# Attention and feed-forward in one Trainium2 kernel: tokens kept on chip, attention head by head

## The chip, the cores and the metric

The kernel runs on the 8 NeuronCores of one Trainium2 chip. Each core takes one of the 8 sequences (4096 tokens of 1024 channels) and shares nothing with the others. The metric is the device time of the slowest core in microseconds (us). Names: TensorE (PE) multiplies matrices, VectorE (DVE), ScalarE (ACT) and GpSimd (POOL) work element by element, SyncE (SP) issues transfers.

## The reference

For each sequence, with `xn = layernorm(x)`:

```python
q, k, v = split(xn @ Wqkv)                       # 8 heads of 128
pos   = s - [0, 1, 2, 4, ..., 4096]              # offsets; pos < 0 is masked out
tele  = softmax(q . k[pos] / sqrt(128)) @ v[pos]
conv  = causal depthwise convolution of v, 7 taps per channel
fq, fk = elu(q) + 1, elu(k) + 1
low   = fq @ (fk^T v) / (fq . sum(fk) + 1e-6)
h     = (tele + conv + low) @ Wo
xr, xk = mix(xn, xn one token earlier; mu_r), mix(...; mu_k)
ffn   = sigmoid(xr @ Wr) * (relu(xk @ Wk)^2 @ Wv)
y     = x + (xn + h) + ffn
```

## The kernel before, in words

All engines follow programs written out by hand (`sync_prog`, `pool_prog`, `tensor_prog`, `scalar_prog`, `vector_prog`), tied by semaphores; each engine, and SyncE's and GpSimd's issuing of transfers, goes strictly through its own list.

**Phase A** (8 stages of 512 tokens, `for st in range(NST)` with 24 groups of 8 products of 512 columns): tokens are normalised, transposed (L449) and projected (L494) to v, k, q for all heads. ScalarE copies results out of PSUM, the accumulators of the products (L692 to L697). VectorE makes the convolution of v: seven products by a tap's weight (`tap`, L828, on VectorE) and six additions (L850). q, k, v, the convolution and the normalised tokens are stored to internal memory (`q_sp`, `k_sp`, `v_sp`, `cv_sp`, `xn_sp`). `fk^T v` sums up in PSUM (L475).

**Phase B** (32 tiles of 128 tokens, 8 slots each; `NG` slots, the table `PLACES` says which large group stands in which slot): attention of one tile takes all 8 heads. An offset of 128 or more is a whole tile away, so for tiles 2, 4, 8 and 16 back a full 128x128 block of scores is made (L540), of which the mask keeps only the diagonal; offsets 0 to 128 need two blocks (L535). So a late tile has six score blocks and six value products (L558) a head; exponents on ScalarE (L750), masks on VectorE (L933). Low-rank part: L569, L974 to L983. Beside it stand the feed-forward's groups in four kinds, K, R, V (`Wk`, `Wr`, `Wv`) and W (`Wo`), L614. The residual tile `b_x` (three buffers) is loaded (L295), scaled (L782), added to the gate's product (L1006, L1010) and to W's output (L1016), and stored by GpSimd (L438). ReLU is L721, its square L425, tanh (for the sigmoid) L768. The token-shift tiles `b_X` and `b_XS` are loaded from `xn_sp` once a stage (L304, L305), in SyncE's queue as soon as the mix before has used them.

Of the kernel before, what the change touches and what calls it, by code (L numbers as in the profile page):

```python
# [17 lines left out]
CB = 12.0  # L18
SCL = float(1.0 / np.sqrt(128.0))
FAR = (2, 4, 8, 16)  # L20


def masks_np():
    m = np.zeros((2, 128, 128), np.uint16)
    for o in (0, 1, 2, 4, 8, 16, 32, 64, 128):
        for i in range(128):
            p = i - o
            if p >= 0:
                m[0, p, i] = 0xFFFF
            else:  # L30
                m[1, p + 128, i] = 0xFFFF
    eye = np.eye(128, dtype=np.uint16) * np.uint16(0xFFFF)
    far = np.concatenate([eye] * 4, axis=1)
    near = np.concatenate([m[0], m[1], m[0], m[1]], axis=1)
    return np.ascontiguousarray(np.concatenate([far, near, far], axis=1))


def n_far(r):
    return sum(1 for m in FAR if r - m >= 0)


def far_slot(r, m):
    c = r - m
    return c % 6 if m <= 4 else (6 + r % 2 if m == 8 else 8 + r % 2)
# [3 lines left out]
PLACES = {1: ("K", 0), 2: ("K", 1), 3: ("K", 2), 4: ("K", 3), 5: ("K", 4), 6: ("K", 5), 9: ("K", 6), 10: ("K", 7),  # L48
# [5 lines left out]
NG = 32 * NST + 9  # L54


def dense_at(g):
    st, p = g // 32, PLACES[g % 32] if g % 32 in PLACES else None
    if p is None:
        return None  # L60
    if p[0] == "K":
        return ("K", st, p[1]) if 1 <= st < NST else None
    r = 4 * st + p[1]
    if p[0] != "W" and st >= NST:
        return None
# [3 lines left out]
def low_at(g):
    r, o = (g - 5) // 8, (g - 5) % 8  # L70
    return (r, o // 2) if o in (0, 2, 4) and 0 <= r < NT else None


def ht_at(g):
    return (g - 13) // 8 if g >= 13 and (g - 13) % 8 == 0 and (g - 13) // 8 < NT else None


def ring_users():

    where, freed = {}, []  # L80
    for b in range(8):
        where[("K", 0, b)] = len(freed)
        freed.append(("ac_k", b + 1))
    for g in range(NG):
        d = dense_at(g)
        if d is not None:
            where[d] = len(freed)
            freed.append({"K": ("ac_k", 8 * d[1] + d[2] + 1), "R": ("ac_r", 2 * d[1] + d[2] + 1),
                          "V": ("dv_v", 2 * d[1] + d[2] + 1), "W": ("dv_w", 2 * d[1] + d[2] + 1)}[d[0]])
        lo = low_at(g)  # L90
        if lo is not None:
            where[("L",) + lo] = len(freed)
            freed.append(("dv_lo", 3 * lo[0] + lo[1] + 1))
        t = ht_at(g)
        if t is not None:
            where[("T", t)] = len(freed)
            freed.append(("dv_ht", t + 1))
    return where, freed


def score_units():

    order = {}
    for u in range(4 * NT):
        r = u // 4
        for kind in (0, 1, 2):
            if kind == 1 or n_far(r) > 0:
                order[(u, kind)] = len(order)
    return order
# [976 lines left out]
```

## Time and profile before

| | |
|---|---|
| median of 3 runs | 1228.2 us (1222.93 to 1229.67) |
| span of the profiled execution, slowest core | 1230.0 us |
| spans of the 8 cores | 1186.0 to 1230.0 us |
| TensorE, VectorE, ScalarE, GpSimd busy | 85%, 72%, 52%, 13% |
| moved by transfers | 180.5 MB |

A profiled execution has no other time than its span; the time of a run is that of the slowest core, so 1230.0 is to be read beside 1228.2. Busy shares are averages over stages with different bounds.

### The profile page before, as it was taken

What the parts mean: (1) busy time and instruction counts of PE and PEld (TensorE: products, weight loads), DVE (VectorE), ACT (ScalarE), POOL (GpSimd) and SP (SyncE); (2) the same over time, 40 slices, a digit from 0 to 9 for tenths busy, and PEclk for the clock granted to TensorE, in tenths of its full rate; (3) what the DMA queues carried; (4) which work ended last, traced back from release to release, by engine and by line L of the source; (5) the groups of instructions that cost most, each with busy time, mean ns of one, the idle gap of its engine ahead of it and who ended that gap; (6) DMA issues with size and microseconds to landing.
All of it is one profiled execution on the core that took longest, in us unless ns stands there. A gap on an engine that the chain in (4) does not pass through costs nothing.

```text
span 1230.0 us, 24458 instructions; the slowest of 8 cores (1186.0 to 1230.0 us)
## 1 busy us (share of the span) xinstructions
PE 1039.8 (85%) x7557; PEld 600.2 (49%) x7696; DVE 888.3 (72%) x1721; ACT 645.2 (52%) x1044; POOL 159.7 (13%) x180
## 2 busy tenths in 40 slices
PE   0299888797989899829889899898989999899996
PEld 0144445354545455415445555555555555555553
DVE  1087757566685868827978887888788888788774
ACT  2276656665757656404445455455554554555551
POOL 1011111101112010400210210200300301201100
PEclk9999898999989999869999999999999999999998
DMA  9948778666364475872344354553743834735330
GB/s 165 187 95 187 165 160 179 130 155 120 121 122 159 65 184 137 210 174 82 125 147 141 119 171 138 143 176 113 210 161 112 248 131 131 239 113 177 134 112 35
DMA packets 80747, 180.53 MB, mean 147 GB/s; under 512 B 7792, under 2 KB 24176, under 8 KB 80624
## 3 DMA queue, kind: packets, MB, share of 16 engines
q1 hardware_dynamic: 57712, 105.49, 28.2%
q0 software_dynamic: 22912, 73.47, 26.6%
q8 instruction: 68, 1.11, 0.4%
q14 instruction: 55, 0.45, 0.1%
HBM read 134.84 MB, written 58.79 MB: 157 GB/s over the span
## 4 chain that ended last, share of the span: by engine, by line
PE 46%; DMA 18%; DVE 17%; issue 11%; ACT 5%; SPq 1%; DVEq 1%; another core or an unknown queue 0%; ACTq 0%; POOL 0%; POOLq 0%
PE PS L614 18%; PE PS L494 17%; DMA a_x<-x 8%; DMA b_XS<-xn_sp 7%; PE PS L558 3%; DVE b_xr L893 2%; ACT b_e L750 2%; PE PS L475 2%; DMA s_mask<-mask_t 2%; PE PS L540 2%; DVE b_x L1016 2%; PE PS L458 1%; PE PS L535 1%; DVE b_r L1006 1%; DVE b_e L933 1%
## 5 line engine op out<-in xcount | busy, mean ns | idle before, releaser
L494 PE MATMUL PS<-a_xf,a_wq 128*128 128x512 bf16 x1489 | 344.1, 381 | 5.6 <-ACT a_xf L652 1.4
L750 ACT ACTIVATE b_e<-PS,s_con 128x512 bf16<-128x512 f32 (+1 forms) x368 | 219.7, 632 | 190.0 <-PE PS L540 156.1
L494 PEld LDWEIGHTS PS<-a_xf,a_wq 128*128 128x128 bf16 x1536 | 147.5, 99 | 164.9 <-issue 7.5
L614 PE MATMUL PS<-s_wv,b_ka 128*128 128x512 bf16 x487 | 120.7, 389 | 44.0 <-DVE b_r L1006 37.1
L614 PE MATMUL PS<-b_xk,s_wk 128*128 128x512 bf16 x493 | 116.5, 379 | 16.9 <-DVE b_x L1016 13.1
L614 PE MATMUL PS<-b_wo,b_hf 128*128 128x512 bf16 x490 | 119.6, 387 | 10.4 <-DVE b_hf L1037 9.8
L614 PE MATMUL PS<-s_wr,b_xr 128*128 128x512 bf16 x486 | 117.3, 382 | 4.8 <-DVE b_x L1016 2.0
L850 DVE TENSOR_TENSOR a_cv<-a_cv,a_tmp 128x2048 bf16<-128x2048 bf16 x96 | 117.0, 1219 | 3.1 <-DVE a_cv L850 3.1
L828 DVE TENSOR_SCALAR a_tmp<-a_vh,s_cw 128x512 bf16<-128x512 bf16 x384 | 110.3, 354 | 6.1
L558 PE MATMUL PS<-b_vc,b_e 128*128 128x129 bf16 x1288 | 95.0, 221 | 2.5 <-DVE b_e L940 2.4
L805 DVE TENSOR_SCALAR s_mean<-s_sum 128x2 f32<-128x2 f32 x16 | 3.1, 192 | 128.8 <-ACT a_junk L648 128.8
L438 POOL DMA_DIRECT2D y<-b_x x32 | 18.1, 565 | 579.3 <-DVE b_x L1016 532.8
L614 PEld LDWEIGHTS PS<-s_wv,b_ka 128*128 128x128 bf16 x512 | 47.7, 99 | 92.8 <-issue 49.4
L540 PEld LDWEIGHTS PS<-b_q,b_kc 128*128 128x128 bf16 x784 | 63.3, 98 | 55.1 <-issue 0.7
L721 ACT ACTIVATE b_ka<-PS 128x512 bf16<-128x512 f32 x64 | 38.2, 597 | 89.0 <-PE PS L614 88.9
L540 PE MATMUL PS<-b_q,b_kc 128*128 128x128 bf16 x784 | 82.9, 219 | 0.9
L933 DVE TENSOR_TENSOR b_e<-b_e,s_mask 128x1536 uint16<-128x1536 uint16 x64 | 70.4, 1101 | 17.8 <-ACT b_e L750 17.5
L768 ACT ACTIVATE b_r<-PS 128x512 f32<-128x512 f32 x64 | 38.3, 598 | 83.2 <-PE PS L614 61.5
L425 POOL TENSOR_TENSOR b_ka<-b_ka 128x512 bf16<-128x512 bf16 x64 | 75.0, 1176 | 47.5 <-ACT b_ka L721 47.2
L558 PEld LDWEIGHTS PS<-b_vc,b_e 128*128 128x128 bf16 x1288 | 78.6, 98 | 2.8 <-issue 2.6
L614 PEld LDWEIGHTS PS<-b_xk,s_wk 128*128 128x128 bf16 x512 | 47.0, 97 | 65.4 <-issue 18.0
L614 PEld LDWEIGHTS PS<-b_wo,b_hf 128*128 128x128 bf16 x512 | 47.7, 99 | 61.4 <-issue 17.0
(82 smaller groups left out, 1499.1 us busy)
## 6 DMA issues: line engine op xcount, KB each, us to landing
b_vc<-v_sp SPq DMA_DIRECT2D x72, 258.0 KB, 4.5
b_kc<-k_sp SPq DMA_DIRECT2D x72, 256.0 KB, 3.7
a_x<-x SPq DMA_DIRECT2D x32, 512.0 KB, 10.5
b_x<-x SPq DMA_DIRECT2D x32, 512.0 KB, 5.7
y<-b_x POOLq DMA_DIRECT2D x32, 512.0 KB, 2.9
v_sp<-a_vt POOLq DMA_DIRECT2D x8, 1032.0 KB, 7.1
xn_sp<-a_xf POOLq DMA_DIRECT2D x8, 1024.0 KB, 17.7
k_sp<-a_k POOLq DMA_DIRECT2D x8, 1024.0 KB, 9.0
```

What stands on the lines that cost most here:

```text
L425: e.tensor_tensor(b_ka[:, b, :], b_ka[:, b, :], b_ka[:, b, :], ALU.mult).then_inc(SM["po_ka"], 1)
L475: last = e.matmul(bank(5 + h // 3, 129 * (h % 3), 129 * (h % 3) + 129), a_fkt[:, j, h, :], a_vt[:, j, h, :], start=(st == 0 and h % 3 == 0 ...
L494: last = e.matmul(bank(n % 3), a_wq[:, kc, 128 * m:128 * (m + 1)], a_xf[st % 2][:, kc, :], start=(kc == 0), stop=(kc == 7), skip_group_che ...
L540: last = e.matmul(bank(b, 128 * i, 128 * i + 128), b_kc[:, far_slot(r, FAR[i]), h, :], b_q[:, r % 4, h, :], start=True, stop=True, skip_gr ...
L558: last = e.matmul(out, b_e[:, u % 3, c:c + 128], b_vc[:, slot, h, :], start=(i == 0), stop=(i == len(cols) - 1), skip_group_check=True)
L614: last = e.matmul(bank(n % 3), lhs, rhs, start=(kc == 0), stop=(kc == 7), skip_group_check=True)
L721: e.activation(b_ka[:, b, :], bank(n % 3), AF.Relu, scale=float(np.sqrt(0.5))).then_inc(SM["ac_k"], 1)
L750: e.activation(dst, src, AF.Exp, bias=s_con[:, 0:1], scale=SCL).then_inc(SM["ac_e"], 1)
L768: e.activation(b_r[:, 512 * d[2]:512 * d[2] + 512], bank(n % 3), AF.Tanh, scale=0.5).then_inc(SM["ac_r"], 1)
L828: inst = e.tensor_scalar(out[:, :, i, :], src, s_cw[:, h, j:j + 1], None, ALU.mult)
L850: inst = e.tensor_tensor(acc, acc, a_tmp[:, j % 2], ALU.add)
L933: e.tensor_tensor(eb, eb, s_mask[:], ALU.bitwise_and).then_inc(SM["dv_m"], 1)
```

## The change

What it does, in the order of the program:

1. **Start.** `xnT` holds all 4096 normalised tokens, transposed, in SBUF (64 KB a partition); `xn_sp`, `q_sp`, `k_sp`, `cv_sp` are gone. Statistics come from `bn_stats` on VectorE. While tokens arrive, v, k and q of head 0 and k of head 1 are projected (`P0`).
2. **Attention by head.** For each head 48 slots (54 for the last): the next head's v, k, q are projected, half a group a slot. Offsets 32 to 4096 lie in the same residue mod 32, so the 128 tokens of one residue form a group and one 128x128 block of scores serves all of them (`far_scores`, `far_values`; columns 32 apart in `kT`, `qT`). Their weighted values, unnormalised and with the sum of the weights beside them, go to memory (`f_sp`) and come back in windows of 112 queries (`fW`, 4144 pieces of 129 bf16 numbers, 258 B; `vW` likewise). Offsets 0 to 16 come from windows of 112 queries with 128 keys (`near_scores`, `near_values`), where an identity product first brings in `fW`. Head h's result is transposed and stored to `ht_sp`, its v to `vt_sp`.
3. **Feed-forward by stage** (8 stages of 32 groups, eight PSUM banks, no attention beside). The convolution for stage st+1 is made in stage st: the product by a tap's weight on ScalarE (`taps`, 14 blocks of 4 instructions), the addition on VectorE (`conv_add`). The token-shift mix is a tensor_scalar and a tensor_tensor over four channels' blocks in place of one scalar_tensor_tensor. `b_x` has two buffers.

```diff
+def ffn_at(st, f):
+    if f < 8:
+        return ("FK", st, f) if st > 0 else None
+    k, j, b = FFO[f - 8]
+    return ("F" + k, 4 * st + j, b)
...
+        def store_f(h):
+            e.wait_ge(SM["ac_fe"], FCH * (h + 1))
+            e.dma_start(out=f_sp[h, 0:S, :].rearrange("(i b) c -> i b c", b=NGR), in_=fP[:]).then_inc(SM["d_fs"], 16)
+
+        def load_fw(h):
+            e.wait_ge(SM["d_fs"], 16 * (h + 1))
+            if h > 0:
+                e.wait_ge(SM["pe_w"], WN[("NW", h - 1, NCH - 1)] + 1)
+            e.dma_start(out=fW[0:112], in_=f_sp[h].rearrange("(j p) c -> p j c", p=WQ)).then_inc(SM["d_fw"], 16)
...
+        def load_vF(st):
+            if st > 0:
+                e.wait_ge(SM["ac_cp"], 14 * st)
+            e.dma_start(out=vF[:], in_=vt_sp[:, :, 512 * st:512 * st + 520].rearrange("h p c -> p h c")).then_inc(SM["d_vF"], 16)
...
+        def load_xx(r):
+            if r >= 2:
+                e.wait_ge(SM["d_y%d" % (r % 2)], 16 * (r // 2))
+            e.dma_start(out=b_x[:, r % 2, :], in_=x_d[128 * r:128 * (r + 1), :]).then_inc(SM["d_xx%d" % (r % 2)], 16)
...
+        for st in range(NST):
+            if st > 0 and st + 1 < NST:
+                load_xs(st + 1)
+            if st + 1 < NST:
+                load_vF(st + 1)
+                if st > 0:
+                    load_hF(st + 1)
+            for r in range(4 * st + 2, min(4 * st + 6, NT)):
+                load_xx(r)
...
+        def near_values(h, c):
+            b = w_bank(("NW", h, c))
+            e.wait_ge(SM["dv_mn"], NCH * h + c + 1)
+            if c == 0:
+                e.wait_ge(SM["d_vwa"], 16 * (h + 1))
+                e.wait_ge(SM["d_vwb"], 16 * (h + 1))
+                e.wait_ge(SM["d_fw"], 16 * (h + 1))
...
+        def taps(st, i):
...
+            for h in range(4 * q, 4 * q + 4):
+                last = e.activation(tmp[:, i % 2, h % 4, :], vF[:, h, 2 + j:514 + j], AF.Copy, scale=s_cw[:, h, j:j + 1])
+            last.then_inc(SM["ac_cp"], 1)
...
+        for i in range(14):
+            taps(0, i)
+        for st in range(NST):
+            for f in range(32):
+                d = ffn_at(st, f)
+                if d is not None and d[0] == "FK":
+                    relu_k(st, f)
+                if d is not None and d[0] == "FR":
+                    tanh_r(d[1], d[2])
+                    if d[2] == 1:
+                        xx(d[1])
+                if st + 1 < NST and f % 2 == 0 and 2 <= f < 30:
+                    taps(st + 1, f // 2 - 1)
```

The order moves at three places. **SyncE's queue around a token-shift load**, before (`b_kc`, `b_vc`: keys and values, `b_q`: queries, `b_cv`: convolution, of one tile):

```order
L295 DMA b_x<-x 128x1024 [waits d_y0]
L286 DMA b_cv<-cv_sp 128x1024 [waits dv_ht,d_scva,d_scvb]
L304 DMA b_X<-xn_sp 128x8x512 [waits dv_xr,d_sxn]
L305 DMA b_XS<-xn_sp 128x8x512
L264 DMA b_kc<-k_sp 128x1024 [waits pe_pv,d_sk]
```

and in the change, from the third x load of one feed-forward stage to the first of the next (`xs0`: the shifted tokens, `vF`: v for the convolution, `xnT<-ht_sp`: the head results):

```order
L417 DMA b_x_92<-x 128x1024 [waits d_y0]
L417 DMA b_x_92<-x 128x1024 [waits d_y1]
L400 DMA xs0_82<-xnT_57 128x8x512 [waits pe_d]
L405 DMA vF_91<-vt_sp 128x8x520 [waits ac_cp]
L412 DMA xnT_57<-ht_sp 128x8x512 [waits dv_mx,d_hta,d_htb]
L417 DMA b_x_92<-x 128x1024 [waits d_y0]
```

The once-a-stage loads stood behind an x load that waits for a store three tiles back; now they stand behind one that waits for the store of a stage's last tile, and the convolution's v is among them. **ScalarE at the start of a feed-forward stage** in the change (L819: ReLU, L849: products by a tap's weight, L830: tanh, L835: the scaled residual); before, the products stood on VectorE:

```order
L819 ACTIVATE ka<-PS 128x512 x3
L849 ACTIVATE sl_84<-vF,s_cw 128x512 x4
L819 ACTIVATE ka<-PS 128x512 x2
L849 ACTIVATE sl_84<-vF,s_cw 128x512 x4
L819 ACTIVATE ka<-PS 128x512 x2
L849 ACTIVATE sl_84<-vF,s_cw 128x512 x4
L819 ACTIVATE ka<-PS 128x512
L830 ACTIVATE b_r<-PS 128x512
L849 ACTIVATE sl_84<-vF,s_cw 128x512 x4
L830 ACTIVATE b_r<-PS 128x512
L835 ACTIVATE b_x<-b_x,s_nmr,s_one 128x1024
```

Five of the eight ReLUs of a stage now stand behind such products. **TensorE in a head's slots 21 to 23** in the change (L581: projection, L634: low rank, L642: near scores, L592: transposes of v, L654: the identity product, L657: near values):

```order
L581 MATMUL PS<-xnT,wq_58 128x512 x4
L634 MATMUL PS<-kvb,fqT 128x129 [waits dv_lo,dv_kvb,dv_fq]
L642 MATMUL PS<-qT_69,kT_68 128x128 [waits ac_en]
L642 MATMUL PS<-qT_69,kT_68 128x128 x2
L581 MATMUL PS<-xnT,wq_58 128x512 [waits ac_d]
L581 MATMUL PS<-xnT,wq_58 128x512 x3
L592 MATMUL PS<-s_id,vT 128x128 [waits ac_tv,ac_d]
L592 MATMUL PS<-s_id,vT 128x128 x7
L581 MATMUL PS<-xnT,wq_58 128x512 x4
L654 MATMUL PS<-fW,s_id 128x387 [waits dv_lo,dv_mn,d_vwa,d_vwb,d_fw]
L657 MATMUL PS<-vW,eb 128x129 x3
```

Everything that TensorE has left in the head stands behind the identity product, which waits for three loads.

## Rows read from the trace of the kernel before

**Rows 1.** The page: span, and busy time (share) x instructions of each engine.
```profile
span 1230.0 us, 24458 instructions; the slowest of 8 cores (1186.0 to 1230.0 us)
...
PE 1039.8 (85%) x7557; PEld 600.2 (49%) x7696; DVE 888.3 (72%) x1721; ACT 645.2 (52%) x1044; POOL 159.7 (13%) x180
```

**Rows 2.** Stretches: length, busy of PE, PEld, DVE, ACT, POOL, clock, DMA share, GB/s.
```profile
150.00:200.00 50.00, 42.46 (x260) 23.46 (x264) 30.28 (x72) 30.09 (x51) 6.58 (x8) 0.93 0.73 146
...
500.00:549.00 49.00, 23.68 (x156) 13.22 (x156) 23.34 (x37) 12.84 (x22) 12.67 (x11) 0.77 0.96 214
...
900.00:1000.00 100.00, 93.14 (x791) 57.64 (x803) 83.98 (x141) 54.67 (x84) 12.33 (x13) 1.00 0.48 155
```

**Rows 3.** The chain of waits, 440 to 500 us: start, length, what.
```profile
445.46 10.74 PE PS L494 x49
...
457.07 0.45 PE PS L467 x8
457.51 1.73 PE PS L494 x8
...
467.49 1.82 PE PS L475 x32
```

**Rows 4.** Groups by shape: busy us, mean ns of one; idle before.
```profile
L850 DVE TENSOR_TENSOR a_cv<-a_cv,a_tmp 128x2048 bf16<-128x2048 bf16 x96 | 117.0, 1219 | 3.1 <-DVE a_cv L850 3.1
...
L425 POOL TENSOR_TENSOR b_ka<-b_ka 128x512 bf16<-128x512 bf16 x64 | 75.0, 1176 | 47.5 <-ACT b_ka L721 47.2
...
L1016 DVE TENSOR_TENSOR b_x<-b_x,PS 128x512 f32<-128x512 f32 x64 | 43.7, 683 | 34.6 <-PE PS L614 32.5 <-remote 2.1
...
L1027 DVE TENSOR_TENSOR b_t<-b_t,b_t 128x1024 bf16<-128x1024 bf16 x32 | 25.0, 780 | 5.5 <-DVE b_t L964 5.5
L818 DVE TENSOR_SCALAR a_xnb<-a_x,s_mean,s_rstd 128x1024 bf16<-128x1024 f32 x32 | 24.5, 808 | 20.1 <-POOL s_rstd L358 18.3 <-DVE a_fk L865 1.8
...
L988 DVE TENSOR_SCALAR b_eq<-b_eq 128x1024 bf16<-128x1024 bf16 x32 | 13.7, 428 | 2.4 <-ACT b_eq L756 2.4
```

**Rows 5.** The chain of waits at the start.
```profile
5.74 21.45 DMA s_mask<-mask_t
```

**Rows 6.** The timeline of VectorE, the low-rank part of three heads.
```profile
1052.22 0.15 DVE L974 TENSOR_SCALAR s_rz<-PS 128x3 f32<-128x3 f32 x1
...
1052.47 0.18 DVE L976 RECIPROCAL s_rz<-s_rz 128x3 f32<-128x3 f32 x1
...
1052.82 0.56 DVE L983 TENSOR_TENSOR b_t<-PS,s_rz 128x384 bf16<-128x384 f32 x1 [0.17 <-DVE s_rz L976]
```

**Rows 7.** Transfers: median us to landing; b_x alone; all packets of 1055 to 1070 us.
```profile
b_x<-x SPq DMA_DIRECT2D x32, 512.0 KB, 5.7
y<-b_x POOLq DMA_DIRECT2D x32, 512.0 KB, 2.9
v_sp<-a_vt POOLq DMA_DIRECT2D x8, 1032.0 KB, 7.1
...
b_X<-xn_sp SPq DMA_DIRECT2D x8, 1024.0 KB, 9.8
b_XS<-xn_sp SPq DMA_DIRECT2D x8, 1024.0 KB, 14.0
...
DMA to landing us min/median/max: 3.9/5.7/11.9
...
DMA packets 2920, 3.94 MB, mean 262 GB/s; under 512 B 118, under 2 KB 2166, under 8 KB 2918
```

**Rows 8.** ScalarE: two instructions of its timeline, then two groups as in rows 4.
```profile
245.29 0.61 ACT L694 ACTIVATE a_fk<-PS 128x512 bf16<-128x512 f32 x1
245.78 0.59 ACT L695 CAST a_k<-PS 128x512 bf16<-128x512 f32 x1
...
L782 ACT ACTIVATE b_x<-b_x,s_nmr,s_one 128x1024 f32<-128x1024 f32 x32 | 39.9, 1248 | 0.0
...
L648 ACT ACTIVATE a_junk<-a_x 128x1024 bf16<-128x1024 f32 x32 | 33.4, 1043 | 0.0
```

More of the change, by code:

```diff
@@ L19 @@
 SCL = float(1.0 / np.sqrt(128.0))
-FAR = (2, 4, 8, 16)
-def masks_np():
[L24 to L35, printed above, removed]
@@ L69, in low_at @@
[L69 to L98, printed above, removed]
@@ L101, in score_units, with nwin, ngrp, wrows @@
[L101 to L109, printed above, removed]
+WQ, NWIN, NCH = 112, 37, 13
+NGR, FCH = 32, 11
+PADT = 4160
+XW = 4098
+EB = 8
+def nwin(c):
+    return min(3, NWIN - 3 * c)
+def ngrp(c):
+    return min(3, NGR - 3 * c)
+def wrows(c):
+    return 64 if c == NCH - 1 else WQ
+def masks_np():
+    near0, near, far = (np.zeros((128, 128), np.uint16) for _ in range(3))
+    for i in range(128):
+        for o in (0, 1, 2, 4, 8, 16):
+            p = i + 16 - o
+            if 0 <= p < 128:
+                near[p, i] = 0xFFFF
+                if p >= 16:
+                    near0[p, i] = 0xFFFF
+        for o in (1, 2, 4, 8, 16, 32, 64):
+            if i - o >= 0:
+                far[i - o, i] = 0xFFFF
+    return np.ascontiguousarray(np.concatenate([near0, near, near, near, far, far, far], axis=1))
@@ L423, in square @@
         def square(st, b):
             e.wait_ge(SM["ac_k"], 8 * st + b + 1)
[L425 removed]
+            e.tensor_tensor(ka[:, b, :], ka[:, b, :], ka[:, b, :], ALU.mult).then_inc(SM["po_ka"], 1)
         for b in range(8):
             square(0, b)
[L429 to L438 removed]
+        e.wait_ge(SM["pe_a"], AN[("NS", H - 1, NCH - 1)] + 1)
@@ new lines, in pool_prog @@
+        e.dma_start(out=wv[:], in_=wvt_d).then_inc(SM["d_wv"], 16)
+        e.wait_ge(SM["pe_w"], WN[("NW", H - 1, NCH - 1)] + 1)
+        e.dma_start(out=wo[:], in_=wo_d).then_inc(SM["d_wo"], 16)
+        for st in range(NST):
+            for f in range(32):
+                d = ffn_at(st, f)
+                if d is None:
+                    continue
+                if d[0] == "FK":
+                    square(st, f)
+                if d[0] == "FW" and d[2] == 1:
+                    r = d[1]
+                    e.wait_ge(SM["dv_w"], 2 * r + 2)
+                    e.dma_start(out=y_d[128 * r:128 * (r + 1), :], in_=b_x[:, r % 2, :]).then_inc(SM["d_y%d" % (r % 2)], 16)
@@ new lines, in mix_r @@
+        def mix_r(st, q):
+            dd, b = d_of(st), xs[st % 2]
+            for h in range(4 * q, 4 * q + 4):
+                inst = e.tensor_scalar(dd[:, h, :], dd[:, h, :], s_mur[:, h:h + 1], None, ALU.mult)
+            if q == 0:
+                e.wait_ge(SM["dv_xk"], st + 1)
+            n = own(inst)
+            after(n)
+            inst = e.tensor_tensor(b[:, 4 * q:4 * q + 4, :], b[:, 4 * q:4 * q + 4, :], dd[:, 4 * q:4 * q + 4, :], ALU.add)
+            if q == 0:
+                own(inst)
+            else:
+                inst.then_inc(SM["dv_xr"], 1)
+                e.wait_ge(SM["dv_xr"], st + 1)
+                e.tensor_copy(s_rd[:, 39:40], s_con[:, 0:1]).then_inc(SM["dv_mx"], 1)
@@ new lines, in out_add @@
+        def out_add(r, b):
+            n = DN[("FW", r, b)]
+            hf = slice(512 * b, 512 * b + 512)
+            e.wait_ge(SM["dv_y1"], r + 1)
+            e.wait_ge(SM["pe_d"], n + 1)
+            e.tensor_tensor(b_x[:, r % 2, hf], b_x[:, r % 2, hf], bank(dbank(n)), ALU.add).then_inc(SM["dv_w"], 1)
+        mixn = [0]
+        e.wait_ge(SM["d_c"], 96)
+        stats(0)
+        for r in range(NT):
+            if r + 1 < NT:
+                stats(r + 1)
+            norm(r)
+            if r in (12, 20, 28):
+                fk_elu(0, (r - 12) // 8)
```

1597 lines of the change are left out of this document (788 added, 809 removed), and 5 rows, old and new, of the table PLACES.

## The prediction

> **What bounds the kernel now.** I read the page first [rows 1]: the span is 1230.0 us, that of a profiled execution beside a median of 1228.2 us over three runs, so the two agree and every sum below is made against 1230. TensorE is busy 85% of it, VectorE 72%. The stretches [rows 2] show where TensorE is not the bound: the projections run at 42.5 of 50 us with a clock of 0.93, the joint between the two phases (500 to 549) at 23.7 of 49 us with the queues at 0.96, and the late second phase at 93 of 100 us. So before is TensorE-bound except at start and joint, and its many small products matter. The chain of waits [rows 3] gives the price of a product when they follow each other: 10.74 us for 49 of 512 columns, 1.73 us for a group of 8 (0.216 us each), 0.45 us for 8 transposes and 1.82 us for 32 of 129 columns, so 0.057 us for a small one. A late tile of 128 tokens has 64 large and 112 small products, 20.2 us by these prices; 791 recorded products in 100 us [rows 2], a few per cent of records being lost, are 4.6 tiles or 21.5 us each. I take 6 to 7% for switching.
>
> **TensorE's own gain.** Large products stay 3584. Small ones fall from 4112 (scores 1288, values 1288, six kinds of 256) to 2720 (six kinds of 256, four of 296), and 104 identity products of 387 columns (0.165 us each by the same price a column) are new: 1392 x 0.057 - 17 = 62 us less. The joint between the two phases goes as well, 25 us of idle time [rows 2]. If nothing took their place, after would be near 1143.
>
> **Front part.** VectorE now makes the statistics from f32 rows itself. No row shows that operation: per 512 columns it lies between half of the normalisation, 0.40, and an f32 addition, 0.68 [rows 4]; I take 0.6, the nearer kind. A tile costs 2 x 0.6 + 0.33 for two small steps + 0.2 for gaps + 0.81 + 0.1 = 2.7 us (2.3 to 2.9). It starts once the mask has landed: 21 us behind 6 MB before [rows 5], on a queue of its own now, so 15 (8 to 27). 15 + 32 x 2.7 + 5 for the key features + 8 for the last tile's way through = 114 us. The next query projection with its transposes is 18 us of TensorE: 134 in all.
>
> **One head.** A middle head has 24 groups x 1.725 = 41.4, 308 small products x 0.057 = 17.6 and 13 x 0.165 = 2.1: 61 us, with switching 65.4. VectorE beside it: low-rank parts 1.16 us each (from the first to the end of the third row of [rows 6]), near outputs 1.4 (reciprocal, product, addition and two gaps), mask and transposed copy 0.33 each by the 0.78 for 1024 [rows 4], 12.3 of each; 11 far masks; the two feature maps 8 x (0.43 + 0.43 + 0.17 + 0.78) = 14.5: 59 us. ScalarE has some 50. So a middle head is TensorE's, just; head 0 (8 groups) and head 7 (8 groups, and 13 us of token shift) are VectorE's, near 60 and 66.
>
> **The wait in a head.** The far values of a head go out to memory and come back by windows: the store waits for slot 15's copy, the load for the store, and the near values of slot 23 wait for the load, with all of TensorE behind them. Seven slots of 1.36 us less ScalarE's lag are 8.5 us of cover. The store is 1 MB in large pieces: 5 us, between y's 2.9 for half of it and v's 7.1 [rows 7]. The load is 4144 pieces of 258 B, 259 an engine. No row shows such pieces; the nearest stretch [rows 7] moved 2920 packets in 15 us, 82 ns for one of mostly 1024 B. A piece costs between a quarter of that (bytes decide) and all of it: 5 to 21 us, and I take 10, nearer the low end since bytes fell to a quarter, with 2 for the way. 5 + 10 - 8.5 = 7 us of stall (2 to 20). After a stall the clock is granted lower; 0.93 of 50 us in the projections [rows 2] is 3.5 us a stage, I take 2.5. A middle head is 65.4 + 7 + 2.5 = 75, head 0 67, head 7 70: 134 + 67 + 450 + 70 = 721 us. The Trainium skill (DMA: Bandwidth & Descriptors, How a descriptor splits into AXI transactions, and Why small descriptors are slow) counts 32 B beats on 256 B lines and some 3 cycles a packet; by it a piece off its line is an estimated 20 cycles or 24 ns, the load 6 us and the sum 32 us lower. No run here shows it yet.
>
> **The feed-forward's stages: the loads' place in SyncE's queue.** This decides. ScalarE now makes the convolution's products for stage st+1 in stage st (56 a stage), the first at slot 2, ahead of the fourth to eighth ReLU in its order. They wait for vF. SyncE issues vF(st+1) (its order stands in the section on the change) behind the last x load of stage st-1, and that load waits for the store of y two tiles back, the last tile of stage st-1. So no stage's vF can leave before the stage ahead has ended; nothing hides it. I follow one stage from the moment vF lands. A product costs 0.55 us: ScalarE's 512-column copies start 0.49 us apart, and scale and bias by pointer add 0.2 at 1024 (1.25 against 1.04) [rows 8]. (1) Three blocks of products and five ReLUs are 3 x 2.2 + 2.5 = 9.1, the last square on GpSimd 1.2 [rows 4]: at 10.3 the value groups may start. (2) Eight groups, 13.8: first output product at 24.1. VectorE stands in a shift step and adds: 26.5. (3) There are two x buffers now for three: y goes out in 2.9, the next x comes in 4.5 (at least 3.9, mostly 5.7) [rows 7]: 34, where ScalarE has stood 4 us. (4) Two blocks, tanh, the next output's addition, the same 7.4 again: 47.4, a second stand of 5. (5) 1.25, two blocks, the last convolution step 1.22 and three additions of 0.68: 57.7. (6) y 2.9, then x, xs and vF, 2.6 MB in order: b_X and b_XS, 2.1 MB, took 14 beside as much other traffic [rows 7], so 12. The period is 57.7 + 15 = 73 us where TensorE has 55.2. Bounds: with free products, TensorE from 10.3 over 22 groups is 48.5, + 0.7 + 2.9 + 9 = 61; with 0.62 a product and 17 for the loads 84.
>
> Stage 0 is worse. Its 56 products stand after head 7 alone, with 8 MB of weights and 5 MB of tiles in the queues (214 GB/s in such a stretch [rows 2]): 15 us until they can start in earnest, 31 us of them, then vF(1) 8 us, then 55. So the feed-forward takes 15 + 31 + 8 + 55 + 6 x 15 + 6 x 57.7 + 50 (the last, without products) + 3 = 598. VectorE's 14 additions of 1.22 and two shifts (45 us a stage) are covered by the 73; without the late load they would still fit 55.
>
> **Sum.** 721 + 598 = 1319; since two engines lag at the same time in places I already rounded up, I give 1315 us. By the Trainium skill (ScalarE: Activation LUTs, Rules for kernel authors), 0.3 us + 0.83 ns a column for a call, a product would be an estimated 0.72 and the sum some 70 us higher. The trace speaks against it: 512 columns start every 0.49 us.
>
> **Rivals.** (A) On the other side: the queues are short. vF needs 9 us instead of 12, the 258 B pieces arrive within the cover, products cost 0.5: stages of 65, heads of 67 without clock loss. 134 + 62 + 6 x 67.5 + 66 = 667, feed-forward 5 + 28 + 7 + 50 + 6 x 12 + 6 x 52 + 48 + 3 = 525: 1192. It decides below 1222, so if stages are under 68 and the stall under 2 together. For it: b_x has landed in 3.9, and 262 GB/s moved while b_X came; against it: both waits must shrink together. Chance 0.12. (B) The small pieces cost what packets of 1024 B do: stall 20 a head, 1315 + 8 x 13 = 1420. For it: no row shows a piece getting cheaper by size; against: 1024 B packets may be held by bytes. Chance 0.15. (C) ScalarE is the bound: 0.62 a product, 1315 + 8 x 4 = 1347, inside the main case's range. Chance 0.15, within the forecast's sign. (D) The change does not do what it says, the scores not fewer: excluded by the order of instructions; but the gain may be smaller as TensorE waits for the two-bank ping-pong of scores, exponent and mask in heads 0 and 7: + 20. Chance 0.03.
>
> **How the numbers follow.** Main case 0.55 (1240 to 1380), with C 0.70; B 0.15; D 0.03; A 0.12. An independent spread of the bounds (stage -12 to +11 six times, stall -5 to +13 eight times, front -13 to +16, heads -18 to +18), added as squares with the stage and stall bounds each moving as one, gives -100 and +125; the range 1220 to 1400 leaves out A's greater part and B's upper end. A measurement of this kernel can tell some 0.5% (6 us) from no change: faster by more 0.12 (A), within it 0.03 (the lowest edge of the main case), slower 0.85 (all else).
>
> **What would show it.** Right: in stages 1 to 6 ScalarE waits for vF's landing, about 15 us after the last y; TensorE idle 18 us a stage of some 73; the identity products of slot 23 wait for fW once a head; the x copies on ScalarE wait for x's landing twice a stage; TensorE busy under 1000 us; small products fewer. Wrong: stages of 56 to 60 us with no wait on vF, or a chain that runs through VectorE or TensorE within heads. Then A, or a bound I have not seen, holds.

## The result and the profile after

The changed kernel takes 1622.7 us (median of 4 runs, 1618.87 to 1650.76) beside 1228.9 (4 runs) for the kernel before on the same chip: a ratio of 1.322 (1.317 to 1.327). In some runs, the 1650.76 among them, the cores of one die show a lower granted clock and the run is longer; ratios leave such runs out. Forecast were 1315, with a range of 1220 to 1400. The sign and the two waits named are there; the size is not: 308 us are missing.

The page of the kernel after, as [rows 1], with the costliest groups and the loads' times from issue to landing:

```profile
span 1622.1 us, 21962 instructions; the slowest of 8 cores (1590.9 to 1622.1 us)
...
PE 1071.2 (66%) x6291; PEld 559.3 (34%) x6408; DVE 793.2 (49%) x1762; ACT 783.3 (48%) x1241; POOL 140.9 (9%) x155
...
L849 ACT ACTIVATE sl<-vF,s_cw 128x512 bf16<-128x512 bf16 x448 | 282.2, 711 | 230.6 <-DMA vF<-vt_sp 221.5
...
L581 PE MATMUL PS<-wv,ka 128*128 128x512 bf16 x503 | 130.6, 415 | 182.5 <-POOL ka L494 175.3
...
L654 PE MATMUL PS<-fW,s_id 128*128 128x387 bf16 (+1 forms) x104 | 36.6, 352 | 95.0 <-DMA fW<-f_sp 94.9
...
L615 PE MATMUL PS<-qT,kT 128*128 128x128 bf16 x256 | 70.2, 390 | 29.0 <-DVE hT L1011 22.5
...
fW<-f_sp SPq DMA_DIRECT2D x8, 1044.1 KB, 10.0
vF<-vt_sp SPq DMA_DIRECT2D x8, 1040.0 KB, 19.8
...
f_sp<-fP SPq DMA_DIRECT2D x8, 1032.0 KB, 9.2
```

TensorE's 85% became 66%, and no engine is nearer a bound. Read the idle times at the right: TensorE's 175.3 us before the products with `Wv`, which the gate waits for (GpSimd's square, behind a late ReLU), are one and the same wait as ScalarE's 221.5 for vF; they must not be added. TensorE is also busy longer, 1071.2 for 1039.8, though a sixth of its matrix instructions has gone.

The timeline of one change of stages, one of six alike (start, length, engine, what; in brackets the idle time before):

```profile
1117.87 0.53 POOL L512 DMA_DIRECT2D y<-b_x  x1 [12.82 <-DVE b_x L1077]
1120.32 0.53 POOL L512 DMA_DIRECT2D y<-b_x  x1 [1.92 <-DVE b_x L1077]
1120.79 3.03 SPq L417 DMA_DIRECT2D b_x<-x  x2
...
1123.91 0.61 SPq L400 DMA_DIRECT2D xs<-xnT  x1
1124.61 0.62 SPq L405 DMA_DIRECT2D vF<-vt_sp  x1
1125.42 2.73 SPq L412 DMA_DIRECT2D xnT<-ht_sp  x1
1142.52 2.56 ACT L849 ACTIVATE sl<-vF,s_cw 128x512 bf16<-128x512 bf16 x4 [23.84 <-DMA vF<-vt_sp]
...
1154.27 5.80 PE L581 MATMUL PS<-wv,ka 128*128 128x512 bf16 x16 [26.88 <-POOL ka L494]
```

The order is the forecast's: last y, then x, xs, vF, hF (`xnT<-ht_sp`, the head results); ScalarE stands 23.8 us, TensorE 26.9. Stretches of the same core, first a head's run and its wait, then a stage's wait and its run (length, busy of PE, PEld, DVE, ACT, POOL, clock, DMA share, GB/s, as [rows 2]):

```profile
371.00:442.00 71.00, 61.40 (x435) 35.52 (x441) 40.89 (x125) 40.08 (x66) 0.53 (x1) 0.98 0.27 59
442.00:460.00 18.00, 8.43 (x69) 5.11 (x69) 5.35 (x21) 6.05 (x9) 0.00 (x0) 0.88 0.89 176
1124.00:1143.00 19.00, 3.38 (x16) 1.36 (x14) 0.00 (x0) 0.48 (x1) 0.00 (x0) 0.70 1.00 183
1143.00:1212.00 69.00, 55.11 (x241) 24.56 (x247) 42.81 (x56) 46.70 (x76) 12.25 (x12) 0.89 0.17 61
```

And the steps of the chain of waits that answer to the forecast's terms: the far values of heads 2 and 3, the fW of head 7, the store of the last head result at the joint, and vF of stages 1, 2 and 7.

```profile
352.59 7.50 DMA f_sp<-fP
360.22 10.08 DMA fW<-f_sp
...
441.83 8.53 DMA f_sp<-fP
450.48 9.88 DMA fW<-f_sp
...
815.86 22.66 DMA fW<-f_sp
885.55 27.84 DMA ht_sp<-hT
...
950.38 21.76 DMA vF<-vt_sp
1038.37 17.27 DMA vF<-vt_sp
...
1487.69 16.24 DMA vF<-vt_sp
```

Laid beside the forecast's clock (its sum of 1319), with the landings of fW and vF as marks (those inside a head are placed by its slots, good to some 10 us):

| stretch | forecast | measured | more |
|---|---|---|---|
| six head periods, fW of head 0 to fW of head 6 | 6 x 75 | 545 (6 x 90.8) | 95 |
| fW of head 6 to fW of head 7 | 75 | 101 | 26 |
| from there to vF(1) landed | 92 | 134 | 42 |
| start and head 0, up to fW of head 0 (what is left of vF(1)'s landing: 775 forecast, 972 measured) | 158 | 193 | 34 |
| vF(1) to vF(2) | 70 | 84 | 14 |
| five stage periods | 5 x 72.7 | 448 (5 x 89.7) | 85 |
| vF(7) landed to the end | 111 | 118 | 7 |

### The profile page after: what moved, and what is told of

Its sections match the earlier page's. It is cut to its first block, busy times and chain, and to the rows that moved or that the text cites. A ratio compares the mean times of both kernels' runs of the same rounds, so it can differ in the third digit from the quotient of the medians.

```text
span 1622.1 us, 21962 instructions; the slowest of 8 cores (1590.9 to 1622.1 us)
## 1 busy us (share of the span) xinstructions
PE 1071.2 (66%) x6291; PEld 559.3 (34%) x6408; DVE 793.2 (49%) x1762; ACT 783.3 (48%) x1241; POOL 140.9 (9%) x155
## 4 chain that ended last, share of the span: by engine, by line
PE 38%; DMA 27%; DVE 11%; issue 10%; ACT 8%; SPq 3%; POOL 1%; DVEq 1%; ACTq 0%; POOLq 0%; another core or an unknown queue 0%
PE PS L581 28%; DMA vF<-vt_sp 9%; DMA fW<-f_sp 6%; ACT sl L849 6%; DMA f_sp<-fP 4%; PE PS L615 3%; DMA y<-b_x 2%; DMA ht_sp<-hT 2%; DVE t L996 2%; DVE b_x L1077 2%; PE PS L665 1%; DVE hT L1011 1%; SPq L372 1%; DMA s_muk<-muk 1%; DMA b_x<-x 1%
## 5 line engine op out<-in xcount | busy, mean ns | idle before, releaser
L849 ACT ACTIVATE sl<-vF,s_cw 128x512 bf16<-128x512 bf16 x448 | 282.2, 711 | 230.6 <-DMA vF<-vt_sp 221.5
L581 PE MATMUL PS<-xnT,wq 128*128 128x512 bf16 x1462 | 384.4, 387 | 4.2 <-issue 0.7
L581 PE MATMUL PS<-wv,ka 128*128 128x512 bf16 x503 | 130.6, 415 | 182.5 <-POOL ka L494 175.3
L1059 DVE TENSOR_TENSOR xnT<-xnT,sl 128x2048 bf16<-128x2048 bf16 x84 | 102.7, 1223 | 230.4 <-DMA xnT<-ht_sp 167.6
L581 PEld LDWEIGHTS PS<-xnT,wq 128*128 128x128 bf16 x1536 | 144.0, 101 | 121.7 <-issue 8.5
L581 PEld LDWEIGHTS PS<-wv,ka 128*128 128x128 bf16 x512 | 52.9, 105 | 256.4 <-issue 207.2
L581 PE MATMUL PS<-xk,wk 128*128 128x512 bf16 x500 | 116.2, 384 | 15.9 <-DVE b_x L1077 15.0
L799 ACT ACTIVATE eb<-PS,s_con 128x384 bf16<-128x384 f32 (+1 forms) x104 | 59.0, 567 | 127.9 <-PE PS L642 127.5
L581 PE MATMUL PS<-wr,xs 128*128 128x512 bf16 x501 | 117.6, 385 | 3.2 <-DVE b_x L1077 2.3
L968 DVE TENSOR_TENSOR eb<-eb,s_mask 128x384 uint16<-128x384 uint16 (+1 forms) x104 | 37.8, 363 | 144.7 <-ACT eb L799 144.5
L654 PE MATMUL PS<-fW,s_id 128*128 128x387 bf16 (+1 forms) x104 | 36.6, 352 | 95.0 <-DMA fW<-f_sp 94.9
L494 POOL TENSOR_TENSOR ka<-ka 128x512 bf16<-128x512 bf16 x64 | 76.5, 1214 | 192.3 <-ACT ka L819 192.2
L581 PE MATMUL PS<-wo,sl 128*128 128x512 bf16 x128 | 32.2, 410 | 88.1 <-ACT b_r L830 83.2
L615 PE MATMUL PS<-qT,kT 128*128 128x128 bf16 x256 | 70.2, 390 | 29.0 <-DVE hT L1011 22.5
L581 PE MATMUL PS<-wo,xnT 128*128 128x512 bf16 x373 | 85.1, 379 | 0.6
L835 ACT ACTIVATE b_x<-b_x,s_nmr,s_one 128x1024 f32<-128x1024 f32 x32 | 39.7, 1239 | 92.0 <-DMA b_x<-x 92.0
L791 ACT ACTIVATE eb<-PS,s_con 128x384 bf16<-128x384 f32 (+1 forms) x88 | 50.6, 574 | 68.0 <-PE PS L615 64.3
L581 PEld LDWEIGHTS PS<-xk,wk 128*128 128x128 bf16 x512 | 49.7, 99 | 75.6 <-issue 21.7
L581 PEld LDWEIGHTS PS<-wr,xs 128*128 128x128 bf16 x512 | 50.5, 99 | 65.4 <-issue 7.2
```

The source lines that it names most:

```text
L494: e.tensor_tensor(ka[:, b, :], ka[:, b, :], ka[:, b, :], ALU.mult).then_inc(SM["po_ka"], 1)
L581: last = e.matmul(bank(dbank(n)), lhs, rhs, start=(kc == 0), stop=(kc == 7), skip_group_check=True)
L615: last = e.matmul(bank(b, 128 * i, 128 * i + 128), group(kT[h % 2], 16, 3 * c + i), group(qT[h % 2], 0, 3 * c + i), start=True, stop=True, ...
L654: e.matmul(bank(b, 0, 129 * n), s_id[:], fW[:, 3 * c:3 * c + n, :].rearrange("p j c -> p (j c)"), start=True, stop=False, skip_group_check ...
L791: e.activation(eb[:, e_far(h, c) % EB, 0:m], bank(3 + n % 2, 0, m), AF.Exp, bias=s_con[:, 0:1], scale=SCL).then_inc(SM["ac_ef"], 1)
L799: e.activation(eb[:, e_near(h, c) % EB, 0:m], bank(3 + n % 2, 0, m), AF.Exp, bias=s_con[:, 0:1], scale=SCL).then_inc(SM["ac_en"], 1)
```

## The experiments

Ratios are to the kernel before, measured in the same batch, with their 95% intervals; the change has 1.322. Where a gain is given behind a ratio, it is the difference of the ratios times 1229 us. A kernel differs from the changed one by its diff alone, unless the text says on which it is built. The expectations speak of single periods; what is measured is given as a mean, over heads 1 to 6 between the issues of fW (91.7 us in the change) and over stages 1 to 6 between those of vF (89.5).

**1. The place of vF in SyncE's queue.**

```diff
+        load_vF(1)
         for st in range(NST):
-            if st > 0 and st + 1 < NST:
-                load_xs(st + 1)
+            load_xx(4 * st + 2)
+            load_xx(4 * st + 3)
+            if st + 2 < NST:
+                load_xs(st + 2)
+                load_vF(st + 2)
+                load_hF(st + 2)
             if st + 1 < NST:
-                load_vF(st + 1)
-                if st > 0:
-                    load_hF(st + 1)
-            for r in range(4 * st + 2, min(4 * st + 6, NT)):
-                load_xx(r)
+                load_xx(4 * st + 4)
+                load_xx(4 * st + 5)
```

> The same loads, but SyncE issues a stage's xs, vF and hF ahead of the x loads that wait for that stage's last two stores. Theory (the order of SyncE's queue costs ScalarE the wait of some 20 us a stage): the wait of the tap products for vF goes from 221 us to under 70 in all (the first two stay), and the period of a feed-forward stage from 88 to 68-72 us; about 110 us less, near 1510. Rival (the stage is bound by ScalarE and the x waits, and the vF wait only hides what comes next): the period stays above 80 and the time above 1570.

1547.1 us, 1.253 (1.241 to 1.264): 0.069 less, about 85 us, where I expected some 110. SyncE's queue shows vF leaving ahead of the stage's end now:

```profile
1174.38 0.61 SPq L400 DMA_DIRECT2D xs<-xnT  x1
1185.49 0.38 SPq L405 DMA_DIRECT2D vF<-vt_sp  x1
1186.07 0.43 SPq L412 DMA_DIRECT2D xnT<-ht_sp  x1
1197.49 2.00 SPq L417 DMA_DIRECT2D b_x<-x  x2
```

The mean period is 77.2 us (952.2 to 1415.4 in six), here 73.6 (1111.89, not shown, to 1185.49). The period stays above the 68 to 72 that I expected. ScalarE's wait for vF fell from 221.5 to 128.8 us (under 70 expected), and did not go: the place cost 12 us a stage, not all of the wait.

**2. No far part.**

```diff
-                e.wait_ge(SM["d_fw"], 16 * (h + 1))
...
-            e.matmul(bank(b, 0, 129 * n), s_id[:], fW[:, 3 * c:3 * c + n, :].rearrange("p j c -> p (j c)"),
-                     start=True, stop=False, skip_group_check=True)
```

> Leaves out the far part of the attention's sum: no identity product with fW and no wait for its load; the store and the load themselves stay. Theory (TensorE stands for fW once a head, 95 us in all, and restarts at the lower clock): 95 + 17 for the identity products + some 15 of clock = 110 to 130 us less, near 1500, head period from 91 to 76. Rival (VectorE or the two-bank ring of scores and transposes takes over): head period stays above 84, time above 1560.

1518.2 us, 1.231 (1.222 to 1.240): 0.091 less, 112 us or 14 a head, of which the 104 identity products are up to 4.6 (36.6 us of busy time in their group). The head period went from 91.7 to 78.7. The kernel lacks the far part of the attention.

**3. Contiguous queries for the far scores.** Here the moving operand's columns lie 2 B apart for 64 B, so the scores are those of other pairs.

```diff
-                ... group(qT[h % 2], 0, 3 * c + i),
+                ... qT[h % 2][:, 128 * (3 * c + i):128 * (3 * c + i) + 128],
```

> Changes what the far scores compute: the moving operand (queries) is 128 neighbouring columns in place of columns 32 apart; the stationary one stays 32 apart. Theory (columns 64 bytes apart stream slower, 0.21 against 0.057 us a product, 256 products): the product falls from 390 ns to near 220 and the time by up to 39 us, less where another wait takes over. Rival (the slow part is the strided weight load, 148 ns): products stay near 390 ns, time unchanged.

1595.3 us, 1.297 (1.287 to 1.307): 31 us less. The far scores in this kernel, products and weight loads:

```profile
L615 PE MATMUL PS<-qT,kT 128*128 128x128 bf16 x256 | 33.6, 243 | 33.5 <-DVE hT L1011 32.3 <-ACT vT L741 0.5 <-ACT eb L791 0.4
L615 PEld LDWEIGHTS PS<-qT,kT 128*128 128x128 bf16 x256 | 24.0, 151 | 42.5 <-issue 41.1
```

390 ns became 243, 70.2 us of busy time 33.6: 4.6 us a head. The head period gave back less, 3.3 (91.7 to 88.4). The keys are still 64 B apart, and their weight load still takes 151 ns where those of `wr` and `wo` take 98. What else waits at these products is VectorE's copy of the head result (hT).

**4. The far values stored ahead of the next head's v.** In the change SyncE issues the 1 MB store of v 0.4 us before that of the far values.

```diff
-            if h < H - 1:
-                store_vt(h + 1)
...
             store_f(h)
             load_fw(h)
+            if h < H - 1:
+                store_vt(h + 1)
```

> SyncE issues the store of the far values and their load ahead of the store of v that stood before them. Theory (the store's 9.2 us hold a second megabyte ahead of it in the same queue): store 5 to 6 us, so 3 to 4 us less wait in each of 7 heads, 25 us in all. Rival (the store takes its 9 us by itself, or the wait for the other two loads takes over): no change.

1566.4 us, 1.272 (1.261 to 1.283): 61 us less, over twice what I expected. The store fell from 9.2 to 4.5 us, the head period from 91.7 to 84.5, TensorE's wait for fW from 94.9 to 48.5, and VectorE's for exponents from 144.5 to 96.9.

**5. The later two residual tiles scaled after the products** (on top of kernel 1).

```diff
-                    if d[2] == 1:
+                    if d[2] == 1 and d[1] % 4 < 2:
                         xx(d[1])
...
+                if f in (22, 28):
+                    xx(4 * st + (2 if f == 22 else 3))
```

> e1_vf_early, with the scaling of a stage's third and fourth residual tile placed later in ScalarE's order, behind two more blocks of tap products. Theory (with vF early, what is left above TensorE's 55 us a stage is ScalarE standing for those x tiles, 102 us in all, with its products queued behind): the wait falls to under 40 us, the period from 73 to 64-68, 1547 to about 1500. Rival (VectorE, whose additions queue behind the gate that needs the tile, keeps the pace): period stays 72-74, time unchanged.

1520.1 us, 1.228 (1.219 to 1.238): 0.024 less. The mean stage period went from 77.2 to 71.9, between the theory's 64 to 68 and where it started; ScalarE's wait for x did fall, from 102.1 to 20.8 us.

**6. The head result copied by ScalarE** (`ht_out` moved to its program, on top of kernel 4), so that the two-bank ring of transposes and scores is freed by an engine that is not behind.

> e4_store_f_first, with the copy of the transposed head result (13 a head) moved from VectorE to ScalarE. Theory (TensorE's waits inside a head, some 70 us on that copy in all, come from a two-bank ring that VectorE frees late, its queue full of the near outputs): those waits go, 5 to 8 us less a head, 1566 to about 1515. Rival (any engine frees it as late, or the ScalarE queue behind it now holds the scores' exponents): unchanged or slower.

1523.1 us, 1.231 (1.222 to 1.239): 0.041 less. The head period went from 84.5 to 77.9, and TensorE's waits for this copy from 70.6 to 9.5 us in all.

**7. The convolution's products without a weight by pointer.**

```diff
-                ... AF.Copy, scale=s_cw[:, h, j:j + 1])
+                ... AF.Copy)
```

> Changes what the convolution computes: its products are copies without the weight by pointer. Theory (the pointer costs part of the 711 ns and 0.61 us start to start): 0.5 us start to start, so 448 x 0.1 = 45 us less of ScalarE and 30 to 40 us of time. Rival (the price is that of reading and writing SBUF at 512 columns): still about 700 ns, time unchanged.

1618.0 us, 1.306 (1.292 to 1.320): the interval reaches from 37 us less to 2; within the profile a product takes 622 ns for 711, and VectorE's additions got slower with it:

```profile
L849 ACT ACTIVATE sl<-vF 128x512 bf16<-128x512 bf16 x448 | 241.3, 622 | 225.0 <-DMA vF<-vt_sp 215.7 <-DVE sl L1059 7.1 <-DVE xnT L1059 2.0
L1059 DVE TENSOR_TENSOR xnT<-xnT,sl 128x2048 bf16<-128x2048 bf16 x84 | 109.0, 1298 | 202.8 <-DMA xnT<-ht_sp 163.6 <-ACT sl L849 39.1
```

Inconclusive in size; it excludes that the products' length was the main miss.

**8. Kernels 1 and 4, and the joint's loads put in the order of their use.** The store of the last head result and hF(0) are issued ahead of the first two x loads, and GpSimd issues `Wo` only when hF(0) has landed.

> e1_vf_early and e4_store_f_first together, and at the joint between head 7 and the feed-forward the head result's store and load ahead of the first x loads, with the load of Wo held back behind them. Theory (the parts add, and the 28 us store there is contention with 8 MB of weights): 85 + 60 us from the first two and 15 to 25 from the joint, so 1622 to about 1455-1475. Rival (one queue's gain is eaten by another wait): above 1490.

1485.7 us, 1.200 (1.191 to 1.210), above the 1455 to 1475 expected. Kernels 1 and 4 alone give 1.322 - 0.069 - 0.050 = 1.203, so they add, and the joint's order gave nothing: the store of the last head result still took 24 us. In this kernel `Wo` leaves after it; what it shares the queues with are `Wv` (issued at 829.32) and vF(0), 1 MB that SyncE issues 1.1 us ahead of the store (834.21 and 835.27).

**9. All of this together.**

> All of the reordering at once: vF and the x loads issued early, far values stored ahead of the head's v, the head result's copy on ScalarE, the later two residual tiles scaled after the products. My theory: these are separate waits in separate stretches, so they add: the joint kernel's 1.200, less 0.024 for the late residuals and 0.041 for the copy on ScalarE: a ratio of 1.135 to 1.15, 1400 to 1420 us. Rival: they share one limit (ScalarE, which now has both the copies and the products), then above 1440.

1394.1 us, 1.133 (1.123 to 1.143): they add.

**10. Wr and Wv held back** (on top of 9).

```diff
+        e.wait_ge(SM["d_fw"], 16 * H)
         e.dma_start(out=wr[:], in_=wrt_d).then_inc(SM["d_wr"], 16)
...
+        e.wait_ge(SM["d_hF0"], 16)
         e.dma_start(out=wv[:], in_=wvt_d).then_inc(SM["d_wv"], 16)
```

> The kernel before this one of the series, with the load of wr held until the last head's far windows have landed and the load of wv until the first head-result tile has. Theory: in head 7 and at the joint the small loads share the queues with 8 MB of weights; without them the wait for fW in head 7 falls from 22.8 to about 10 us and the store of the head result from 24 to under 8: 15 to 30 us less than the kernel without it. Rival: the weights come too late, TensorE waits for wr, wv or wo in the first stage, and nothing is gained.

1376.7 us, 1.121 (1.112 to 1.129): 17 us less in the medians of one batch, though the intervals overlap. In the profile head 7's fW took 9.6 us for 24.6, the store of the last head result 13.4 for 20.4 (under 8 expected; vF(0) still stands ahead of it), and vF(1) left 91.9 us after head 7's fW was issued, for 115.0. The rival is there too: TensorE stands 35.3 us for `Wv`, for 3.7 in kernel 9. How much of that is time lost wasn't separated; it stays in all later kernels (34.5 in kernel 15).

**11. Near scores later** (on top of 10): they stand in slots 25 to 37, one in every slot, which gives fW 14 slots of cover for 8.

> As the one ahead, and the near scores of a head in slots 25 to 37, one in every slot, near values in 29 to 41, transposes of the result in 32 to 44: 14 slots between the far values' end and the identity product for 8. Theory: the wait for fW goes from the middle heads, their period falls from 78 to about 70, 40 to 50 us less. Rival: VectorE, whose near work of 1.9 us a slot is now packed in 13 slots, takes over and TensorE waits for the masked exponents: no gain, or slower.

1377.3 us, 1.122 (1.106 to 1.138): nothing gained. The wait for fW went (8.3 us, once, for 36.3), and the mean head period stayed at 77 (76.7 for 77.8). One such period of the kernel:

```profile
407.00:484.80 77.80, 71.08 (x525) 41.07 (x524) 44.08 (x134) 51.37 (x90) 0.53 (x1) 1.00 0.49 95
```

My theory falls, and so does the rival: VectorE is at 44. TensorE has 71 us of work in 77.8. I had read the whole wait of 8 heads as time to be won; of one period of kernel 9 (401 to 479) it was 3.1 us, and what went came back as waits at the ring, whose transposes now follow each other in every slot (36.9 us of waiting for hT in all, 9.6 in kernel 10).

**12. The head bare** (no far sum, contiguous queries, ScalarE's copy).

> Leaves out the far part's sum (no identity product, so nobody waits for fW in the heads) and reads the far scores' queries from consecutive columns, so the scores are of other pairs; the head result is copied by ScalarE. Theory: the forecast's 65.4 us for a middle head without its wait was right, and what it left out was these three things: a head period of 62 to 68 us. Rival: something else lengthens a head, then the period stays above 72.

1437.7 us, 1.171 (1.157 to 1.185). The period is 68.7 us (238.03 to 581.37 in five), just above my upper edge. Against kernel 11, which doesn't wait for fW in a middle head either, the period is 8.0 less (76.7 to 68.7), and so is TensorE's busy time in one (71.1 to 63.1). So strides and identity products together cost 8.0 us a head, a little less than the 9.2 of their busy times one by one (3 and 2).

**13. hF and xs moved ahead of an x load** (on top of 11). One stage of kernel 11 waited 10 us for vF and then 12 for hF.

```diff
             load_xx(4 * st + 2)
+            if st + 2 < NST:
+                load_hF(st + 2)
+                load_xs(st + 2)
             load_xx(4 * st + 3)
             if st + 2 < NST:
-                load_xs(st + 2)
                 load_vF(st + 2)
-                load_hF(st + 2)
```

> The kernel with late near scores, and the once-a-stage loads that are ready earlier moved ahead of the second x load: hF and xs leave when the mix is done, and vF leaves with nothing but x beside it. In the kernel without this, one stage of 70 us waited 10 us for vF and then 12 for hF, which landed 21 us after its issue. Theory: what is left of the stage's wait is three loads leaving together, so the wait for hF goes and vF lands in 8 to 10 us for 14: period 70 to 62 to 66, in all 25 to 50 us less. Rival: ScalarE's own order (products behind each other) sets the period, then it stays within 2 us of 70.

1343.9 us, 1.094 (1.089 to 1.099): 33 us less. From here on vF changes its place in a stage, so the period is taken between the issues of the last y of stages 0 to 6: 67.0 in the mean (70.0 in kernel 11, 89.3 in the change), the shortest 62.9. That is just above the theory's 62 to 66. And ScalarE still waits 89.6 us for vF.

**14. A second buffer for vF** (on top of 13): vF leaves in mid-stage, with hF and xs behind it, a stage's half ahead of its use. Two edits: the buffer, and the load ahead of hF.

> As the one ahead, with a second buffer for vF (in the space of the first stage's head result), so that from the third load on vF leaves a whole stage before its use. Theory: without any wait for vF a stage is TensorE's, 55.2 us and some switching: period 56 to 60 in stages 2 to 6, 20 to 40 us less than the kernel without it, near 1290 to 1320 us. Rival: ScalarE, with 48 us of work in each stage in an order that alternates with TensorE's, or the two x buffers hold it at 62 or more.

1349.9 us, 1.100 (1.097 to 1.103), mean period 67.8: no gain. From the list of waits of this kernel (who waits, for whom, us in all, times, longest):

```profile
DVE b_x L1084 <- ACT b_x L857: 101.7, 16, 20.5
...
ACT b_x L857 <- DMA b_x<-x: 56.1, 13, 16.2
...
ACT sl L871 <- DMA vF<-vt_sp: 41.8, 3, 21.8
```

The wait for vF is gone but for the first three, at the joint; the wait for x has taken its place (56.1 us for 21.1 in kernel 13). Three loads of 1 MB (vF, hF, xs) now stand ahead of the x load that waits for a store of y.

**15. The same load where the queues are empty** (on top of 14): `load_vF(st + 3)` behind the last x load of a stage.

> The kernel with two vF buffers, with the load of vF moved once more: behind the last x load of a stage, a whole stage ahead of its use, where the queues move 3 GB/s. In the kernel without this, vF, hF and xs left together in mid-stage, the store of y and the next x behind them landed late, and ScalarE and VectorE waited for x instead of for vF. Theory: then neither is waited for: period 65 to 58 to 61, 25 to 45 us less than either kernel ahead of it. Rival: the ring of two x buffers (output, store, load, scale, 12 us from one use to the next) and ScalarE's order hold 63 or more.

1320.3 us, 1.080 (1.061 to 1.098), 30 us less by the medians of two batches; the interval is wide and just touches kernel 14's (from 1.097), so the profile has to decide. Two stages of it:

```profile
985.00:1048.00 63.00, 57.94 (x268) 25.84 (x266) 50.64 (x63) 49.47 (x79) 10.20 (x12) 1.00 0.57 118
1048.00:1110.00 62.00, 56.92 (x257) 25.02 (x255) 47.34 (x56) 47.79 (x77) 10.20 (x12) 0.97 0.38 120
```

The mean period is 62.5, from the second on 60 to 62, between the theory's 58 to 61 and the rival's 63; TensorE is at 57 of 62 with the clock at 0.97 to 1.00, and no load is waited for longer than 1.6 us in these two stages. So what held the stage at 68 was the collision, not the ring of two x buffers. This is the fastest version, and still some 8% slower than the kernel before. Further steps (a third x buffer, the start, the wait for `Wv`) weren't tried.

## Why the prediction was wrong

The two waits and the sign were right; what failed are the sizes of several terms. TensorE's own work was priced too low (strided and identity products), a wait was put at nothing for the middle heads (the two-bank ring), and the loads at head 7, at the joint and between stages were priced as if alone. By the table, the heads from 1 to 7 are 121 us of the miss, the joint 42, the stages 99, the start with head 0 34, the end 7.

**The start.** 10 us late: the last projection ahead of head 0 ends at 143.6, forecast 134. The constants landed at 23.4 for 15, within the bounds of 8 to 27, and that is most of it. The statistics took 0.68 a row of 512 columns for my 0.6, within their bounds too.

**TensorE's own gain (62 us less).** Failed. I priced all small products at 0.057 us, a row of contiguous columns. The far scores read columns 64 B apart: 256 x 0.143 = 37 us more (kernel 3). The gain was named in numbers of products, and their form had changed. The identity products are 36.6 us of busy time for the 17 of the sum. The sign that I gave, TensorE busy under 1000 us, fails by more than this: kernel 12 has neither and is at 1015.4. After a long wait the products are slower as well: behind the 26.9 us of idle time above, the granted clock was 0.50 from 1154.3 to 1158.3, the lower level of 1.2 GHz, and ten products took 4.00 us of busy time; from 1158.3 to 1163 it was 0.96, and 21 took 4.65.

**One head (65.4 us).** Too low. The measured period comes down in these steps: 91.7, less 7.2 for the store's place (kernel 4), less 6.6 for the ring (kernel 6), less 1.2 for what was left of the wait (kernel 11), less 8.0 for strides and identity products (kernel 12), leaves 68.7. The forecast had 63.3 + 2.1 for the identity products + 7 for the wait + 2.5 for the clock = 75. So 5.4 are missing in the bare head, and why is open; 5.9 are strides and identity products, 8.0 for 2.1. The other 6.6 is that transposes and scores share a ring of two banks that VectorE frees. I had this only as rival D and only for heads 0 and 7; it holds in every head.

**The wait in a head (7 us).** The load was right: 10.0 us for 10. The store was not: 5 us forecast, 9.2 measured, because the same queue had issued another MB 0.4 us ahead. Alone it takes 4.5 (kernel 4). The order of issues was in my hands and I didn't lay the two side by side. TensorE's wait for fW was 11.9 us a head, but taking it away gave 7.2 + 1.2 = 8.4, which is no more than the 9.5 of the sum with the clock. So the store was priced too low and the rest of the wait too high, and together they are not what lengthened the heads. By the Trainium skill (DMA: Bandwidth & Descriptors, How a descriptor splits into AXI transactions, and Why small descriptors are slow) the load would have been an estimated 6 us at most; the measured 10.0 decides against that. Rival B, pieces at the price of 1024 B packets, is refuted too: it would have needed 21.

**Head 7 and the joint (+68 us).** The forecast put "15 us until they can start in earnest" where 8 MB of weights were in the queues, and no term at all for head 7's fW beside Wr, 22.66 us. Measured were 22.66 for fW, priced at 10, and 27.84 for the result's store, priced with the 15; beside that store stood `Wv`, `Wo`, vF(0) and two x. Kernel 10 gave back 17 us by holding the weights; the rest of the 68, like the 24 in head 0 (where the store took 13.67 for 5), wasn't separated, and stays open.

**The stages (72.7 us forecast, 89.7 measured).** The mechanism was right, and kernel 1 shows it: with vF's place changed alone, 12 us a stage go. Both terms were too small. The loads after the last y are 12 in the forecast; vF alone took 16 to 27 from issue to landing, some 20 in the mean, since y's store, x, xs, vF and hF share the queues and hF (1 MB) stood in no sum of mine. From vF's landing to the next vF issue I had 57.7 + 3, and 69 to 70 were measured (1143 to 1212). In that term a block of four products takes 2.56 us for my 2.2, five on the path and nine in part; the granted clock is 0.89 in it, for which the stages' sum had nothing. (The times written for step 5 of that sum come to 8.9 us, and 10.3 were added, so it was 1.4 too long there.) By the Trainium skill (ScalarE: Activation LUTs, Rules for kernel authors) a product was an estimated 0.72. I set that aside by a row of copies out of PSUM, start to start. The trace after has 0.71 for the length, as the page has it, and 0.61 to 0.62 from start to start, so the page was right on what it states and my 0.55 too low; 0.07 x 56 is 4 us a stage.

**Rivals.** A (faster) was to decide with stages under 68 and a stall under 2. Kernel 15 has stages of 62.5 and hardly a stall, and is still 8% slower: its heads take 77 where A had 67.5, so A's own point was wrong by the strides, the identity products and the head's excess. C, the product at 0.62, is what happened to that term, and it was priced well; it wasn't the largest. D's ring is real, in other heads than it said. What no case held was that both waits meet a second load.

**The range.** It took the terms' errors as independent, and their lower side is 85 by its own bounds (72, 40, 13 and 18 as squares), not 100. The errors all had one sign. In head 7, at the joint and in the stages' loads (8 us a stage) they were one error, transfers priced as if alone, at most 115 us of the miss; in the middle heads it was TensorE's work and the ring.

## What to carry to other kernels

Price a transfer by what the same queues carry in the same 20 us, its own neighbours in the issue list first, and put the urgent one ahead. When a load is moved out of a wait, look at which transfer it meets in its new place: here the wait went from vF to x and the kernel's time stayed, and a place with empty queues gave the time back. When a change makes products fewer by gathering columns, price the products by a row with that stride, or call the gain open. And where two kinds of product share a ring of banks, ask which engine frees it and what stands ahead of that in its order: here it was 6.6 us a head.

## What the runs showed of the hardware

- A product of 128 columns with the moving operand's columns 64 B apart takes 390 ns in the records and 0.27 us of busy time, 243 ns and 0.13 us with contiguous ones; a weight load of such columns 148 to 151 ns for 98 to 100.
- ScalarE's 512-column copy in SBUF takes 711 ns with a scale by pointer and 622 ns without.
- A load of 4144 pieces of 258 B takes 10.0 us; beside 2 MB of weights it took 22.66. The issue of a 149 KB load of such pieces, 0.4 us behind 1 MB of them (vW), held SyncE for 5.1 to 19.5 us, 10.2 in the median.
- A store of 1 MB, issued 0.4 us behind another, takes 9.2 us, alone 4.5.
- After TensorE had stood 26.9 us, its granted clock was 0.50 (1.2 GHz) for the next 4 us and 0.96 in the 4.7 behind them.
